# Attention cores with the maxima turned quad by quad, three score buffers, and normalisation on GpSimd

## What was changed

- Three score banks in a ring instead of two; the bank for turning is gone. 32 units are done ahead of the first step.
- A quad's maxima are split into three bf16 parts by GpSimd while still by query, turned by four bf16 matmuls into one slot of the ring, copied by ScalarE and sent by one DMA. The fixed rows of k are -1, so nothing is negated.
- A quad's output stays by feature. Its sums go by DMA to 128 partitions, VectorE inverts them, they go through memory and are spread over 32 partitions a head, and GpSimd multiplies. Each quad is stored by feature, so the output product needs no turn.
- q and k are stored feature by feature over all heads, with weight columns reordered on ScalarE. A stack takes three loads for each of q and k instead of six; the first batch is loaded quad by quad.

```diff
-Q_REPS = [(0, 0), (1, 0), (2, 0), (3, 1), (4, 1), (5, 2)]
-K_REPS = [(0, 0), (1, 1), (2, 2), (3, 0), (4, 1), (5, 0)]
+Q_REPS = [(0, 3, 0), (3, 2, 1), (5, 1, 2)]
+K_REPS = [(0, 3), (3, 2), (5, 1)]
...
+        def load_q(eng, b, par, h0, h1, done):
+            for r, n, part in Q_REPS:
+                src = k.split[ds(b, 1), 0, part, :, h0:h1, :].rearrange("b e h t -> b e (h t)").broadcast_to((n, HD, (h1 - h0) * N))
+                eng.dma_start(qs[par][r * HD:(r + n) * HD, h0:h1, :].rearrange("e h t -> e (h t)"), src).then_inc(done, 16)
...
+                def parts(q, nth, par, first=False):
...
+                    nc.gpsimd.tensor_copy(pt[:, :, 0:4], rm).then_inc(s_part, 1)
+                    pool.wait_ge(s_part, done * 4 + 1)
+                    nc.gpsimd.tensor_tensor(maxrest[:, :, :], rm, pt[:, :, 0:4], ALU.subtract).then_inc(s_part, 1)
+                    wait_apart(ph, pool, s_part, done * 4 + 2)
+                    nc.gpsimd.tensor_copy(pt[:, :, 4:8], maxrest[:, :, :]).then_inc(s_part, 1)
+                    pool.wait_ge(s_part, done * 4 + 3)
+                    nc.gpsimd.tensor_tensor(pt[:, :, 8:12], maxrest[:, :, :], pt[:, :, 4:8], ALU.subtract).then_inc(s_part, 1)
+
+                def normalise(nth, q):
+                    wait_apart(ph, pool, s_over[q % 2], nth * 32 + q // 2 * 16 + 16)
+                    nc.gpsimd.tensor_tensor(turned[q][:, :], turned[q][:, :], over[q % 2][:, :], ALU.mult).then_inc(s_norm, 1)
...
-                    nc.tensor.matmul(s_bank[u % 2][:, 0:n], ...
+                    nc.tensor.matmul(s_bank[slot_of(u) % RING_BANKS][:, 0:n], ...
...
-                        last = nc.tensor.transpose(m_bank[0:H // 2, i * P:(i + 1) * P], rowmax[par][:, i, half * 8:half * 8 + 8], k.ident[:, :])
+                        last = nc.tensor.matmul(s_bank[slot % RING_BANKS][0:12, i * P:(i + 1) * P], maxpart[q % 2][:, i, :], ident16[:, :],
+                                                start=True, stop=True)
...
-                def turn_quad(q, nth, emptied, count):
...
-                        last = nc.tensor.transpose(m_bank[:, i * P:(i + 1) * P], turned[q % 2][:, i * P:(i + 1) * P], k.ident[:, :])
...
+                def move_sums(nth, q):
+                    sp.wait_ge(s_out, nth * QUADS + q + 1)
+                    sp.dma_start(total[q % 2][:, :], turned[q][HD::VW, :]).then_inc(s_total[q % 2], 16)
+
+                def keep_recips(nth, q):
+                    sp.wait_ge(s_inv, nth * QUADS + q + 1)
+                    sp.dma_start(k.recips[ds(nth, 1), q].rearrange("b j t -> (b j) t"), inverse[q % 2][:, :]).then_inc(s_kept[q % 2], 16)
+
+                def spread_recips(nth, q):
+                    sp.wait_ge(s_kept[q % 2], nth * 32 + q // 2 * 16 + 16)
+                    sp.dma_start(over[q % 2][:, :], k.recips[ds(nth, 1), q].rearrange("b (j a) t -> (b j) a t", a=1).broadcast_to((4, VW, N))
+                                 ).then_inc(s_over[q % 2], 16)
...
     def load(self, eng, b, it, par):
...
+        for c in range(KC):
+            eng.dma_start(self.atT[par][:, c, :], self.k.attn[ds(b, 1), QUADS // KC * c:QUADS // KC * (c + 1)]
...
-    def turn(self, pe, it, par):
...
-    def copies(self, act, it, par):
```

More of the change, by code:

```diff
@@ L293, in _ @@
                 if own:
[L295 to L301, removed]
+                    nc.gpsimd.memset(head_of[:, :], 0.0).then_inc(s_same, 1)
                 for p in ALLX:
@@ L422, in _ @@
                         pe.wait_ge(s_sq[par], it * 4 + 4)
-                        for j in range(4):
-                            last = nc.tensor.matmul(ps[0][32 * j:32 * j + 32, :], head_of[:, :], square[j][:, :], start=True, stop=True)
+                        for j, (s, m) in enumerate(QK4):
+                            last = nc.tensor.matmul(ps[0][32 * s:32 * s + 32, :], head_of[:, :], square[j][:, :], start=(m == 0), stop=(m == 1))
                         last.then_inc(s_n2[par], 1)
@@ L627, in phase_core @@
         rowmax = ph.two("rowmax", [P, TB, H])
[L628 to L633, removed]
+        maxrest = ph.sb("maxrest", [P, TB, 4])
+        maxpart = ph.two("maxpart", [P, TB, 12], BF16)
+        maxrow = ph.two("maxrow", [12, N], BF16)
+        ident16 = ph.sb("ident16", [P, P], BF16)
+        turned = [ph.sb(f"turned{q}", [P, N]) for q in range(QUADS)]
+        total, inverse = ph.two("total", [P, 4 * N // P]), ph.two("inverse", [P, 4 * N // P])
+        over = ph.two("over", [P, N])
         masked = causal or mask is not None
@@ L637, in phase_core @@
             neg_ident = ph.sb("neg_ident", [P, P], BF16)
+            scratch = [ph.sb(f"scratch{j}", [P, N]) for j in range(RING_BANKS)]
         if causal:
@@ L647, in phase_core @@
         s_v = ph.pair("values_loaded")
-        s_s, s_max = ph.pair("scores"), ph.pair("maxima")
-        s_mt, s_nm, s_nh, s_nr, s_nmid, s_nlo = (ph.sem(x) for x in ("max_turned", "neg", "neg_high", "neg_rest", "neg_middle", "neg_low"))
-        s_mrow = [ph.pair(f"max_rows_half{h}") for h in range(2)]
+        s_s, s_max, s_part = ph.sem("scores"), ph.sem("maxima"), ph.sem("max_parts")
+        s_mt, s_mc, s_mrow = ph.sem("max_turned"), ph.sem("max_copied"), ph.pair("max_rows")
         s_t, s_exp = ph.pair("scoresT"), ph.pair("probs")
@@ new lines, in store, with quads, batch @@
+                def store(nth, q):
+                    sp.wait_ge(s_norm, nth * QUADS + q + 1)
+                    sp.dma_start(k.attn[ds(nth, 1), q].rearrange("b p t -> p (b t)"), turned[q][:, :]).then_inc(s_store[q], 16)
+                def quads(nth, p):
+                    for back, move in ((3, store), (2, keep_recips), (1, move_sums), (2, spread_recips)):
+                        if is_quad(nth, p, back):
+                            move(*quad_at(nth, p, back))
+                def batch(it, par, nth, left=2):
+                    if mask is not None and left == 2:
+                        sp.wait_ge(s_addq[par], it + 1)
+                        sp.wait_ge(s_onek[par], it + 1)
+                        load_mask(nth + 2, par)
+                    for p in range(QUADS):
+                        quads(nth, p)
+                        if p == 2 and left == 2:
+                            sp.wait_ge(s_t[1], nth * STEPS + STEPS // 2)
+                            load_half(0, nth + 2, par)
+                    if left == 2:
+                        sp.wait_ge(s_t[1], nth * STEPS + STEPS)
+                        load_half(1, nth + 2, par)
@@ L704, in _ @@
                         wait_apart(ph, sp, s_pv[1], nth * (STEPS // 2) + STEPS // 2)
                         load_values(nth + 2, par)
[L706 to L710, removed]
+                load_q(sp, 0, 0, 0, 4, s_ld0[0])
+                if mask is not None:
+                    load_mask(0, 0)
@@ new lines, in _ @@
+                load_q(sp, 0, 0, 4, 8, s_ld0[1])
+                load_values(0, 0)
+                for q in range(2, QUADS):
+                    load_q(sp, 0, 0, 4 * q, 4 * q + 4, s_ld0[q])
+                if mask is not None:
+                    load_mask(1, 1)
+                load_half(0, 1, 1)
+                load_half(1, 1, 1)
+                load_values(1, 1)
+                batch(0, 0, 0)
+                batch(0, 1, 1)
+                with sp.Fori(1, B // 2 - 1) as it:
+                    for par in ALLX:
+                        batch(it, par, it * 2 + par)
@@ L712, in _ @@
+                batch(B // 2 - 1, 0, B - 2, left=1)
+                batch(B // 2 - 1, 1, B - 1, left=0)
+                for p in range(3):
+                    quads(B, p)
+                for q in range(QUADS):
+                    sp.wait_ge(s_store[q], B * 16)
             @block.gpsimd
@@ new lines, in normalise, with batch @@
+                def normalise(nth, q):
+                    wait_apart(ph, pool, s_over[q % 2], nth * 32 + q // 2 * 16 + 16)
+                    nc.gpsimd.tensor_tensor(turned[q][:, :], turned[q][:, :], over[q % 2][:, :], ALU.mult).then_inc(s_norm, 1)
+                def batch(it, par, nth, first=False, left=2):
+                    for p in range(QUADS):
+                        if p < QUADS - 1:
+                            parts(p + 1, nth, par, first)
+                        elif left:
+                            parts(0, nth + 1, 1 - par)
+                        if mask is not None and p == 0 and left and not first:
+                            pit, ppar = prior(it, par)
+                            pool.wait_ge(s_t[1], nth * STEPS)
+                            one_mask(pit + 1, ppar)
+                        if mask is not None and p == 2 and left == 2:
+                            pool.wait_ge(s_max, (nth + 1) * UNITS)
+                            add_mask(it + 1, par)
+                        if is_quad(nth, p, 2):
+                            normalise(*quad_at(nth, p, 2))
@@ new lines, in _ @@
+                if mask is not None:
+                    add_mask(0, 1)
+                    one_mask(0, 1)
```

(118 more changed lines are left out.)

391 lines of the change are left out of this document (170 added, 221 removed).

## What the kernel has to compute

```python
scores = jnp.einsum('bhld,bhsd->bhls', Q, K) / jnp.sqrt(jnp.float32(dk))
scores = jnp.where(mask, ...)            # causal in the first, given in the second
attn = jax.nn.softmax(scores, axis=-1)
ctx = jnp.einsum('bhls,bhsd->bhld', attn, V)
return ctx.reshape(b, l, d) @ W_O + b_O
```

## Baseline

| | |
|---|---|
| time, median of three | 2855.84 us |
| profiled execution, time | 2856.29 us |
| profiled execution, span | 2854.5 us |
| mean granted TensorE clock | 0.902 |
| TensorE matmul busy | 2372.0 us (83%) |
| VectorE busy | 1596.0 us (56%) |
| ScalarE busy | 1288.2 us (45%) |
| GpSimd busy | 641.1 us (22%) |

### Its profile

The page is one execution under the profiler, slowest core; times in us unless marked ns, Lnnn a source line. Parts: engine busy times, 40 slices in busy tenths (PEclk is TensorE's granted clock), DMA queues, the critical chain, the costliest instruction groups (busy, mean ns, idle before and its releaser), DMA issues. The chain is left out here.

```text
span 2854.5 us, 43894 instructions
## 1 busy us (share of the span) xinstructions
PE 2372.0 (83%) x12790; PEld 1253.3 (44%) x12839; DVE 1596.0 (56%) x4403; ACT 1288.2 (45%) x1996; POOL 641.1 (22%) x509
## 2 busy tenths in 40 slices
PE   6948989979389999997719998589969589999965
PEld 3413444456223333333619997356646222222233
DVE  6756767535377776771600000446635478878657
ACT  4714556626326665564103332123316347767721
POOL 4530101003421111211340000454433300000022
PEclk9968999989669999998859999699989779999977
DMA  3475766256945544521655554200005865555122
GB/s 132 159 151 80 120 107 95 54 171 207 203 70 84 89 75 75 80 41 49 212 168 191 177 179 145 66 23 0 0 28 194 203 84 86 101 84 87 34 69 66
DMA packets 254898, 302.46 MB, mean 106 GB/s; under 512 B 19600, under 2 KB 217744, under 8 KB 254608
## 3 DMA queue, kind: packets, MB, share of 16 engines
q1 hardware_dynamic: 211488, 223.33, 36.4%
q10 hardware_dynamic: 40176, 68.82, 8.3%
q0 software_dynamic: 3072, 8.39, 0.9%
HBM read 200.86 MB, written 98.44 MB: 105 GB/s over the span
## 5 line engine op out<-in xcount | busy, mean ns | idle before, releaser
L909 ACT ACTIVATE core_probs<-core_t 128x1024 f32<-128x1024 f32 (+3 forms) x768 | 680.6, 912 | 429.7 <-PE core_t L832 187.0
L785 PE MATMUL core_s<-core_ks,core_qs 96*128 96x512 bf16 (+3 forms) x1536 | 531.5, 383 | 180.3 <-DMA core_ks<-qk_split 87.1
L829 PE MATMUL core_t<-core_qs,core_ks 99*128 99x512 bf16 (+3 forms) x1536 | 479.8, 359 | 12.9 <-ACT core_probs L909 7.4
L986 DVE CUSTOM_DVE_ANT_0 core_scratch<-core_s,core_add_q 128x512 f32<-128x512 f32 x512 | 342.6, 690 | 168.3 <-PE core_s L785 134.5
L785 PEld LDWEIGHTS core_s<-core_ks,core_qs 96*128 96x128 bf16 x1536 | 128.3, 98 | 671.4 <-DVE core_rowmax L989 223.2
L989 DVE TENSOR_REDUCE core_rowmax<-core_s 128x1 f32<-128x512 f32 x512 | 334.7, 688 | 84.3 <-PE core_s L785 80.2
L816 PE MATMUL core_o<-core_probs,core_vs 128*32 128x512 f32 (+3 forms) x3072 | 371.5, 556 | 0.7 <-ACT core_probs L909 0.7
L986 DVE CUSTOM_DVE_ANT_0 core_scratch<-core_s,core_ahead_q 128x128 f32<-128x128 f32 (+3 forms) x512 | 235.0, 489 | 115.1 <-PE core_s L785 105.2
L747 POOL TENSOR_TENSOR core_negrest<-core_negmax,core_negpart 8x512 f32<-8x512 f32 x48 | 55.2, 1150 | 1047.8 <-ACT core_negpart L926 1047.8
L829 PEld LDWEIGHTS core_t<-core_qs,core_ks 99*128 99x128 bf16 x1536 | 150.0, 99 | 145.1 <-ACT core_probs L909 40.5
L1568 DVE TENSOR_TENSOR moe_y<-moe_bank,moe_b 128x256 f32<-128x256 f32 x39 | 16.6, 425 | 323.7 <-PE moe_bank L1509 323.7
(11 more groups left out here) (230 smaller groups left out, 3342.2 us busy)
## 6 DMA issues: line engine op xcount, KB each, us to landing
moe_w1t<-in_moe_w ACTq DMA_DIRECT2D x39, 1024.0 KB, 4.9
qk_split<-proj_parts SPq DMA_DIRECT2D x96, 384.0 KB, 2.7
core_qs<-qk_split SPq DMA_DIRECT2D x288, 128.0 KB, 4.7
core_ks<-qk_split SPq DMA_DIRECT2D x252, 128.0 KB, 7.6
v_heads<-proj_v SPq DMA_DIRECT2D x24, 1024.0 KB, 5.0
core_vs<-v_heads SPq DMA_DIRECT2D x24, 1024.0 KB, 10.9
attn_out<-core_attn SPq DMA_DIRECT2D x24, 512.0 KB, 3.4
proj_cx<-in_ctx ACTq DMA_DIRECT2D x16, 512.0 KB, 4.5
```

The lines of the kernel that those rows point to most:

```text
L785: nc.tensor.matmul(s_bank[u % 2][:, 0:n], qs[par][0:SROWS, h, i * P:(i + 1) * P], ks[par][0:SROWS, h, 0:n], start=True, stop=True).then_in ...
L829: last = nc.tensor.matmul(out, ks[par][0:MROWS, h, kt * P:(kt + 1) * P], qs[par][0:MROWS, h, c0:N], start=True, stop=not masked)
L909: nc.scalar.activation(probs[s % 2][:, 2 * pair:2 * pair + 2, c0:N], t_bank[pair][:, :, c0:N], ACT.Exp, scale=scale).then_inc(s_exp[pair], 1)
L986: nc.vector.tensor_tensor_reduce(out=scratch[u % 2][:, 0:n], in0=s_bank[u % 2][:, 0:n], in1=add, scale=1.0, scalar=-3.0e38, op0=ALU.add, o ...
```

## Timing with the edit

| | before | after |
|---|---|---|
| time, median | 2854.97 us (4 runs) | 3278.43 us (4 runs) |
| profiled execution, span | 2854.5 us | 3276.3 us |
| mean granted TensorE clock | 0.902 | 0.847 |
| TensorE matmul busy | 2372.0 us (83%) | 2374.0 us (72%) |
| VectorE busy | 1596.0 us (56%) | 1542.2 us (47%) |

The account below looks back on a forecast made before the run. It held cores 0 and 1 bound by TensorE, core 2 by VectorE and TensorE waiting for each other through two score banks. Gains 45 + 25 + 10 + 27 + 45 + 10, less 32, made 130 us: 2725 us, range 2655 to 2800.

Parts of the forecast that it names:

- A step of core 2 shrinks from 3.28 to about 2.9 us with a third score bank: Core 2, no mask: VectorE and TensorE wait for each other through two score banks; 0.38 us over some 120 steps, 45 us off.
- Cheap bf16 turns give 25 us in cores 0 and 1, and core 0 10 more: Cores 0 and 1: six f32 turns a batch become four bf16, about 1.6 us less in each of 16 batches; core 0's waits.
- 32 maxima in front of a core instead of 52 or 56 give 27 us: Before each core: 20 fewer maxima at 0.66 us give 13 us, less 4 us for scores placed among batches; 9 us three times.
- The first quad's stacks are a quarter of the bytes, so 45 us less waiting: Before the first score matmul, 87.1 us of waiting for stacks over three cores; loading only the first quad, in longer runs, saves 45 us.
- Output stages lose their turns and copies, 10 us: Output stages: without their turns and copies they take 10 us less.
- The added transfers cost 8 us at each core's end, 24 us in all: Each core's end: four DMAs in a row (sums out, reciprocals kept, spread, quad stored) add about 8 us, 24 us in all.
- The start waits 8 us for column loads: Start of the kernel: waiting for element-wise column loads adds 8 us.
- The strongest way to slower: the turn behind GpSimd, 2965 us: TensorE's quad turn behind four chained GpSimd steps: 2.5 us in each of 96 quads, 240 us, near 2965 us; slower 0.09.

## Review

### Why the prediction was wrong

It said 2725 us (2655 to 2800), from 130 us of gains on 2855; the kernel took 3278 us. The cause is the new way of the normalisation: four dependent DMA transfers per quad, waited for in order by VectorE and GpSimd, behind loads that run on few DMA engines. Without these transfers and products the kernel took 2878 us, so they carry 400 us of the 423 (257 us where the loads are even); with the q stack loaded by six transfers instead of three and nothing else touched it took 3050 us, so 228 us of the loss need the crowding, and with the reciprocals also spread head by head 2960 us.

- **A step of core 2 shrinks from 3.28 to about 2.9 us with a third score bank.** Right: 2.84 us wherever nothing waits. With the normalisation left out and six q loads, core 2 with its end took 424 us instead of 466. Over a whole batch, stalls hid it in the changed kernel.
- **Cheap bf16 turns give 25 us in cores 0 and 1, and core 0 10 more.** The direction is right, the split was not: with the normalisation left out and six q loads core 1, with the maxima in front of it and its end, fell from 570 to 536 us, core 0 only from 397 to 392. Why core 0 gains so little stays open.
- **32 maxima in front of a core instead of 52 or 56 give 27 us.** Right in direction: from a core's first score to its first value sum the changed kernel took 25.0, 41.2 and 28.8 us where it had taken 42.6, 70.2 and 47.3, 65 us less. What the same maxima then cost inside the batches was not measured apart.
- **The first quad's stacks are a quarter of the bytes, so 45 us less waiting.** Wrong: 87.5 us after, 87.1 before. It priced bytes and length of runs and not how many DMA engines a transfer uses. With the q stack in six loads and nothing else changed the wait was 64.7 us, 23 less; the rest of the forecast gain did not come, for a reason that no run shows.
- **Output stages lose their turns and copies, 10 us.** Wrong: from their first matmul to the next stage, or the end, the three stages that begin with the output product took 55.1, 148.4 and 123.0 us where they had taken 46.6, 147.9 and 118.8, 13 us more. In the first of them TensorE waits 10.9 us in three pieces for the attention output to be loaded; the cause was not tried.
- **The added transfers cost 8 us at each core's end, 24 us in all.** This is the step that failed. It counted the four transfers where nothing overlaps them and took them as hidden everywhere else. But two engines that feed TensorE stop for them: VectorE for the sums before it takes further maxima (273.8 us of waiting), GpSimd for the spread reciprocals before it splits the next maxima (1134.3 us of waiting, much of it idle time that costs nothing), and TensorE then waits for GpSimd (189.5 us). An 8 KB transfer that takes 1.85 us behind one quad's store of 256 KB took 19.0 us with 2.5 MB of loads in front as well, and four steps between two turns give only 11.4 us. The ends themselves cost more than 8 us too: from the last value sum to the next stage it was 33.0, 26.9 and 24.0 us in the three cores, before 10.5, 12.1 and 10.9: 50 us more in all, not 24.
- **The start waits 8 us for column loads.** Under-sized: the first matmul came at 42.8 us instead of 18.2. The load of x landed 26.4 us after its issue instead of 6.1, behind the element-wise column copies; that those delay it is argued from the order of the queue, and wasn't tried alone.
- **The strongest way to slower: the turn behind GpSimd, 2965 us.** The path was the right one, the price was put on the wrong part. GpSimd's four steps take 1.2 us and cost little; what it waits for in front of them costs. With turn, ring and steps in place and only the normalisation and the crowded q loads gone, the kernel took 2793 us, 0.979 of before.

Even that kernel gained only 62 us, where the forecast's terms without the core ends make 154. By the first matmuls of the stages, the three cores gave 80 us of 107, the stretches in front of them 16 of 45, the start took 22 us instead of 8, and the output stages took 12 us more instead of 10 less.

What stays open: with even loads and the spread head by head the normalisation still costs 166 us (2960 beside 2793). How that divides between bytes ahead in the queue (half of a batch's stack loads kept all DMA engines busy for some 10 us in the kernel before), the length of the chain, GpSimd's products (1.27 us each, in front of the next split) and the ends of the cores was not measured apart. Nor was the shape of the sums' transfer, which reads four partitions and was the same in every run that had it.

### What to carry to other kernels

Before a DMA chain replaces engine work, look for every engine that waits for a link of it and ask what that engine, working in order, holds up; here VectorE and GpSimd held up TensorE. Take each link's latency behind the largest load that can stand in front of it, not alone: 19.0 us here, not 1.85. When transfers are merged into fewer ones, look at the outermost dimension of each: here a merged load of the same bytes that repeats its source 2 or 3 times at the outside left about three and then two of 16 DMA engines busy for 12 us and held up what stood behind it, where six plain ones ended together. The other queue cures such a wait only in part: moving the bulk loads to ScalarE's queue gave back 205 of 423 us, and keeping them where they were but in six q loads 228.

### What the runs showed of the hardware

- The crowding reaches across queues. With the bulk loads on ScalarE's queue, 8 KB on SyncE's still took 10.3 us. With the bulk loads on SyncE's and the normalisation left out, 12 KB on ScalarE's made TensorE wait 76.3 us over 30 times, and 42.1 us over 19 times once the q stack came by six loads. The Trainium skill (DMA: Bandwidth & Descriptors, section "Issuing engines are not separate DMA queues") says that the issuing engines' queues run on the same 16 DMA engines, and the runs agree.
- A transfer of 256 KB with an outermost dimension of 4 took 5.3 us to its use, the same bytes as four transfers of 32 partitions 3.7 us (medians of 96), for 1.7 us of issue instead of 0.6.
- Stalls of 6 us cost more than themselves. TensorE stood still for 6.09 us before 2654.27; in the 2 us stretches from 2652 to 2658 its granted clock was 0.50, the lower of the two levels, 1.2 GHz, and from 2659 it was 1.00 again. Score matmuls stood 0.43 us apart in the first part (two from 2655.62 to 2656.48) and 0.22 in the second (two from 2659.34 to 2659.77). The mean clock was 0.847 after, 0.902 before and 0.907 in the fastest variant, without the normalisation and with six q loads.
